# A decoder layer with routed experts: four weight staging buffers, refills issued by SyncE, and bias tables

## The diff under test

- `w_in` has four buffers, one for each buffer of the parts, and SyncE issues the refills, after the first row load of an expert: expert e asks for the weights of expert e + 4. The weights of experts 2 and 3 are loaded once `setup` is signalled, ahead of the cross stage's first context loads.
- `e_b1` has four slots; the first bias of expert e + 1 is copied to its slot at the start of expert e, and no drain stands around it.
- The second biases of all experts are loaded at once to one partition (in the place of the later half of `w_in`), split after attention into rows 0 and 32 of a table `b2_r` of 128 partitions, and TensorE takes a slice of it by the expert's number. Its product comes behind the first three of a block instead of ahead of them.

```diff
...
         rw = sb("rw", [P, CH, EXPERTS])
-        b2_in = sb("b2_in", [1, 2, DIM])
-        b2_r = [sb(f"b2_r{k}", [P, DIM], F32R) for k in range(4)]
+        b2_r = sb("b2_r", [P, EXPERTS, DIM], F32R)
         ones_r = sb("ones_r", [P, P], F32R)
...
         setup = step("setup", 6)
-        cleared = step("cleared", 8)
+        cleared = step("cleared", 5)
         warm = step("warm", 2)
...
-        w_in = sb("w_in", [P, 2, WN])
+        w_in = sb("w_in", [P, 4, WN])
+        b2_in = w_in[0:1, 2:4, :].rearrange("p a (e d) -> p (a e) d", d=DIM)
...
         e_xl = sb("e_xl", [P, 2, CH, ROWS], F32R)
-        e_b1 = sb("e_b1", [P, HC])
+        e_b1 = sb("e_b1", [P, 4, HC])
         e_h = sb("e_h", [P, HC, ROWS])
...
-        ld_w = [step(f"ld_w{u}", 48) for u in range(2)]
+        ld_w = [step(f"ld_w{u}", 32) for u in range(4)]
+        ld_b2 = step("ld_b2", 16)
+        b2_hi = step("b2_hi")
+        b1_s = step("b1_s")
         w_hi_s = step("w_hi_s", 4)
...
                              w2[bass.ds(e, 1)].rearrange("a (c p) n -> p (a c) n", p=P)).then_inc(ld_w[u].sem, 16)
-            engine.dma_start(b2_in[:, u], b2[bass.ds(e, 1)]).then_inc(ld_w[u].sem, 16)
...
-            load_w(sp, 0, 0)
-            load_w(sp, 1, 1)
+            sp.dma_start(b2_in, b2.rearrange("(a e) d -> a e d", a=1)).then_inc(ld_b2.sem, 16)
+            for e in range(2):
+                load_w(sp, e, e)
             sp.wait_ge(setup.sem, setup.at(0))
+            for e in (2, 3):
+                load_w(sp, e, e)
...
-            def expert(e, first, end, tail_follows):
+            def expert(e, u, first, end, tail_follows, refills):
                 if tail_follows:
...
                 load(first)
+                if refills:
+                    sp.wait_ge(w_lo_s.sem, w_lo_s.at(e))
+                    load_w(sp, e + 4, u)
                 with sp.If(end > first + 1):
...
                 for u in range(4):
-                    expert(4 * four + u, at[u], at[u + 1], tail_follows=not (last and u == 3))
+                    expert(4 * four + u, u, at[u], at[u + 1], tail_follows=not (last and u == 3), refills=not last)
...
                 if isinstance(i, int) and i == 4:
-                    for k in range(4):
-                        pool.memset(b2_r[k][:].bitcast(F32), 0.0).then_inc(cleared.sem, 1)
+                    pool.memset(b2_r[:].bitcast(F32), 0.0).then_inc(cleared.sem, 1)
                     pool.memset(gw_t[:], 0.0).then_inc(cleared.sem, 1)
...
                 dve.wait_ge(w_hi_s.sem, w_hi_s.at(e, quarter + 1))
-                if quarter == 0:
-                    dve.tensor_copy(b2_r[u][0:1, :], b2_in[:, u % 2])
-                if quarter == 1:
-                    dve.wait_ge(w_lo_s.sem, w_lo_s.at(e, 1))
-                    dve.tensor_tensor(b2_r[u][32:33, :], b2_in[:, u % 2], b2_r[u][0:1, :].bitcast(F32), ALU.subtract)
-                dve.tensor_tensor(w_lo[u][:, at], w_in[:, u % 2, at], w_hi[u][:, at].bitcast(F32), ALU.subtract
+                dve.tensor_tensor(w_lo[u][:, at], w_in[:, u, at], w_hi[u][:, at].bitcast(F32), ALU.subtract
                                   ).then_inc(w_lo_s.sem, 1)
...
             dve.wait_ge(cleared.sem, cleared.at(0))
+            dve.wait_ge(b2_hi.sem, b2_hi.at(0))
+            for half_ in range(2):
+                at = slice(half_ * EXPERTS // 2, (half_ + 1) * EXPERTS // 2)
+                dve.tensor_tensor(b2_r[32:33, at], b2_in[:, at], b2_r[0:1, at].bitcast(F32), ALU.subtract)
             dve.tensor_scalar(minus_bias[:], gate_bias[0:X_HEADS], -1.0, None, ALU.mult)
...
             skewed(act, PAIRS, 4, attention)
-
-            def split_w(e, u, half_of_e, quarters=range(4)):
-
-
-                act.wait_ge(ld_w[u % 2].sem, ld_w[u % 2].at(half_of_e))
+            act.wait_ge(ld_b2.sem, ld_b2.at(0))
+            act.copy(b2_r[0:1], b2_in).then_inc(b2_hi.sem, 1)
+
+            def split_w(e, u, four_of_e, quarters=range(4)):
+
+
+                act.wait_ge(ld_w[u].sem, ld_w[u].at(four_of_e))
                 for quarter in quarters:
                     at = slice(quarter * WN // 4, (quarter + 1) * WN // 4)
-                    act.copy(w_hi[u][:, at], w_in[:, u % 2, at]).then_inc(w_hi_s.sem, 1)
-
-            def refill(e, u):
-
-                act.wait_ge(w_lo_s.sem, w_lo_s.at(e))
-                load_w(act, e + 2, u % 2)
+                    act.copy(w_hi[u][:, at], w_in[:, u, at]).then_inc(w_hi_s.sem, 1)
...
                     split_w(i // 4, i // 4, 0, [i % 4])
-                if isinstance(i, int) and i == 6:
-                    refill(0, 0)
...
-            def hidden(i, m):
+            def hidden(i, u, m):
...
                     act.wait_ge(h_lo[m].sem, h_lo[m].at(i - 1))
-                act.activation(e_h[:, m], ps_hid[m], ACT.Gelu, bias=e_b1[:, m:m + 1]).then_inc(hidden_s[m].sem, 1)
+                act.activation(e_h[:, m], ps_hid[m], ACT.Gelu, bias=e_b1[:, u, m:m + 1]).then_inc(hidden_s[m].sem, 1)
...
-            def tile(i, split=None):
-
-                hidden(i, 0)
-                hidden(i, 1)
-                hidden(i, 2)
+            def tile(i, u, split=None):
+
+                for m in range(3):
+                    hidden(i, u, m)
                 rows(i + 1)
...
                     split_w(*split, [0])
-                hidden(i, 3)
+                hidden(i, u, 3)
                 for m in range(HC):
...
-            def expert(e, u, half_, first, end, splits, loads):
-                if loads:
-                    refill(e + 1, (u + 3) % 4)
-                act.drain()
-                act.copy(e_b1[:], b1_sb[:, bass.ds(e, 1)].rearrange("p a m -> p (a m)"))
-                act.drain()
-                tile(first, (e + 2, (u + 2) % 4, half_ + 1) if splits else None)
+            def expert(e, u, four_, first, end, splits, follows):
+                act.wait_ge(b1_s.sem, b1_s.at(e))
+                if follows:
+                    act.copy(e_b1[:, (u + 1) % 4], b1_sb[:, bass.ds(e + 1, 1)].rearrange("p a m -> p (a m)")
+                             ).then_inc(b1_s.sem, 1)
+                tile(first, u, (e + 2, (u + 2) % 4, four_ + (u + 2) // 4) if splits else None)
                 with act.If(end > first + 1):
                     with act.Fori(first + 1, end) as i:
-                        tile(i)
-
-            refill(1, 1)
+                        tile(i, u)
+
             act.wait_ge(ld_b1.sem, ld_b1.at(0))
+            act.copy(e_b1[:, 0], b1_sb[:, 0]).then_inc(b1_s.sem, 1)
             act.wait_ge(store.sem, store.at(SEQS - 1))
-            split_w(2, 2, 1)
+            split_w(2, 2, 0)
             act.wait_ge(tiling.sem, tiling.at(0))
...
                     begun = not (isinstance(four, int) and four == 0 and u == 0)
-                    expert(4 * four + u, u, 2 * four + u // 2, at[u], at[u + 1],
-                           splits=begun and (not last or u < 2), loads=begun and (not last or u == 0))
+                    expert(4 * four + u, u, four, at[u], at[u + 1],
+                           splits=begun and (not last or u < 2), follows=not (last and u == 3))
...
-            def downs(i, u, k, ms):
+            def downs(i, e, u, k, ms):
...
                         pe.wait_ge(y_out.sem, y_out.at(i + 1, k + 1))
-                        pe.matmul(ps_y[k], ones_r[:], b2_r[u][:], start=True, stop=False)
                     cols = slice(W1N + m * DIM, W1N + (m + 1) * DIM)
                     mm = products(ps_y[k], [((e_hh[:, m, rows_], e_hl[:, m, rows_]),
-                                             (w_hi[u][:, cols], w_lo[u][:, cols]))], False, m == HC - 1)
+                                             (w_hi[u][:, cols], w_lo[u][:, cols]))], m == 0, m == HC - 1)
+                    if m == 0:
+                        pe.matmul(ps_y[k], ones_r[:], b2_r[:, bass.ds(e, 1)].rearrange("p a d -> p (a d)"),
+                                  start=False, stop=False)
                     if k == BLOCKS - 1:
...
-            def tile(i, e, u, u_before):
+            def tile(i, e, u, e_before, u_before):
...
                 if has(i - 1):
-                    downs(i - 1, u_before, 0, (0, 1))
+                    downs(i - 1, e_before, u_before, 0, (0, 1))
                 ups(i, u, 2)
...
                 if has(i - 1):
-                    downs(i - 1, u_before, 0, (2, 3))
+                    downs(i - 1, e_before, u_before, 0, (2, 3))
                 ups(i, u, 3)
                 if has(i - 1):
-                    downs(i - 1, u_before, 1, range(HC))
+                    downs(i - 1, e_before, u_before, 1, range(HC))
...
             def expert(e, u, first, end):
-                tile(first, e, u, (u + 3) % 4)
+                tile(first, e, u, e - 1, (u + 3) % 4)
                 with pe.If(end > first + 1):
                     with pe.Fori(first + 1, end) as i:
-                        tile(i, e, u, u)
+                        tile(i, e, u, e, u)
...
             for k in range(BLOCKS):
```

(2 more changed lines are left out.)

## What the kernel has to compute

```python
x = x + attention(layernorm(x), Wq, Wk, Wv, Wo)                  # 32 sequences of 128 tokens, 256 wide
x = x + gated_cross(layernorm(x), ctx, ctx, Wi, Wf, gn)          # 8 heads
x = x + ffn(layernorm(x))                                        # routed experts, below

logits = h @ router_w + router_b                                 # 16 experts
topw, topi = top_k(softmax(logits), 4)
topw = topw / sum(topw)
combine = sum(one_hot(topi, 16) * topw[..., None], axis=2)
for e in range(16):                                              # w1: 256 x 512, w2: 512 x 256
    out += (gelu(h @ w1[e] + b1[e]) @ w2[e] + b2[e]) * combine[:, e, None]
```

## The kernel as it stood

| | value |
|---|---|
| median of 3 runs | 993.01 us (992.29 to 994.28) |
| the profiled execution | 993.94 us, its span 992.2 us |
| TensorE busy | 909.6 us, 92% |
| TensorE weight load busy | 854.8 us, 86% |
| VectorE busy | 650.2 us, 66% |
| ScalarE busy | 598.6 us, 60% |
| GpSimd busy | 435.5 us, 44% |
| queue of SyncE (q1) | 47.07 MB, 17.5% of the 16 engines' span |
| queue of ScalarE (q10) | 14.70 MB, 4.5% |
| software queue (q0) | 38.03 MB, 21.4% |
| HBM read, written | 52.82 MB, 46.92 MB |

### Its profile

How to read it: one execution, slowest core, us unless ns; L and a number is a source line. 1 busy time by engine, 2 the same in 40 slices (tenths; PEclk the granted TensorE clock), 3 DMA queues, 4 the chain that set the end, 5 groups by cost and what they waited for, 6 DMA issues and landing times.

```text
span 992.2 us, 26389 instructions
## 1 busy us (share of the span) xinstructions
PE 909.6 (92%) x7049; PEld 854.8 (86%) x7050; DVE 650.2 (66%) x2054; ACT 598.6 (60%) x1724; POOL 435.5 (44%) x593
## 2 busy tenths in 40 slices
PE   9999969999999999982869799979999999799995
PEld 6999958888888889871768799979999989799995
DVE  6777746888888888874255565556565565375553
ACT  4555536777767777762545566557665666475662
POOL 3111100255455455456134355544555555355555
PEclk9999988999999999985788999999999999999998
DMA  6400001243333333324466645665564765645554
GB/s 200 133 0 0 1 24 47 68 146 109 104 112 107 101 109 113 107 88 156 135 150 135 166 75 89 114 116 120 90 142 78 151 129 90 144 73 93 87 88 56
DMA packets 114737, 100.35 MB, mean 101 GB/s; under 512 B 31152, under 2 KB 106048, under 8 KB 114688
## 3 DMA queue, kind: packets, MB, share of 16 engines
q0 software_dynamic: 26976, 38.03, 21.4%
q1 hardware_dynamic: 76484, 47.07, 17.5%
q10 hardware_dynamic: 11228, 14.70, 4.5%
HBM read 52.82 MB, written 46.92 MB: 101 GB/s over the span
## 4 chain that ended last, share of the span: by engine, by line
PE 64%; DVE 9%; DMA 9%; issue 6%; ACT 3%; DVEq 3%; POOL 2%; SPq 1%; ACTq 1%; POOLq 0%
PE psum L1231 36%; DMA out_rows<-e_y,e_idx 8%; PE psum L1376 5%; PE psum L1372 3%; PE psum L1352 3%; PE psum L1418 2%; PE psum L1329 2%; PE psum L1325 2%; DVE w_parts L765 1%; PE psum L1296 1%; PE psum L1358 1%; DVE e_y L950 1%; PE psum L1340 1%; PE psum L1327 1%; PE psum L1241 1%
## 5 line engine op out<-in xcount | busy, mean ns | idle before, releaser
L1231 PE MATMUL psum<-e_xh,w_parts 128*128 (+1 forms) x1152 | 248.8, 289 | 28.1 <-DVE e_xl L936 20.1
L613 POOL DMA_INDIRECT out_rows<-e_y,e_idx x144 | 237.2, 1647 | 59.4 <-issue 56.5
L1231 PEld LDWEIGHTS psum<-e_xh,w_parts 128*128 128x128 f32 x1152 | 197.7, 195 | 31.8 <-issue 31.8
L1231 PE MATMUL psum<-w_parts,e_hh 128*128 128x256 f32 x1152 | 218.9, 285 | 1.3 <-DVE e_hl L942 1.3
L1166 ACT ACTIVATE e_h<-psum,e_b 128x256 f32<-128x256 f32 x288 | 133.1, 475 | 132.5 <-PE psum L1231 116.2
L1231 PEld LDWEIGHTS psum<-w_parts,e_hh 128*128 128x128 f32 x1152 | 177.0, 190 | 2.2 <-DVE e_hl L942 2.1
L1231 PE MATMUL psum<-e_xl,w_parts 128*128 (+1 forms) x576 | 165.1, 287 | 0.0
L1231 PE MATMUL psum<-w_parts,e_hl 128*128 128x256 f32 x576 | 161.0, 279 | 0.0
L600 POOL DMA_INDIRECT routed_rows<-pay,r_dst x128 | 125.4, 980 | 45.5 <-issue 44.6
L936 DVE TENSOR_TENSOR e_xl<-psum,e_xh 128x512 f32 (+1 forms) x73 | 50.4, 691 | 139.8 <-ACT e_xh L1159 139.8
L612 POOL TENSOR_TENSOR tick<-half 1x1 f32 (+1 forms) x144 | 43.3, 300 | 198.9 <-DVE e_y L950 178.7
(11 more groups left out here) (198 smaller groups left out, 1823.0 us busy)
## 6 DMA issues: line engine op xcount, KB each, us to landing
xt_rows<-routed_rows SPq DMA_DIRECT2D x73, 256.0 KB
w_in<-w ACTq DMA_DIRECT2D x28, 512.0 KB
routed_rows<-pad SPq DMA_DIRECT2D x16, 288.0 KB, 2.9
res<-x SPq DMA_DIRECT2D x16, 256.0 KB, 2.8
c_t<-ctx_t SPq DMA_DIRECT2D x32, 128.0 KB
c_x<-ctx_t SPq DMA_DIRECT2D x128, 32.0 KB
out_rows<-res SPq DMA_DIRECT2D x32, 128.0 KB
xt_meta<-routed_rows SPq DMA_DIRECT2D x73, 32.0 KB
```

Of the source, the lines that this page charges most:

```text
L613: pool.indirect_dma_start(out, bass.IndirectOffsetOnAxis(ap=e_idx[k][:], axis=0), e_y[k][:], None, compute_op=ALU.add).then_inc(added[k].s ...
L1231: mm = pe.matmul(out_, a, b, start=(first and n == 0), stop=(last and n == len(todo) - 1))
```

## Forecast, written ahead of the run

TensorE was taken to bound the kernel where the change acts. 20 us gained from ScalarE's relief less 11 lost to the transition and row loads left 9 net: 984 us, range 973 to 997.

## Timing with the edit

New time over old: 1.0065, so slower.

The changed kernel took 1000.26 us, the median of 10 runs (997.02 to 1005.97), beside 994.61 us (990.78 to 998.59, 10 runs) for the kernel before. The ratio is 1.0065 with a 95% interval of 1.0046 to 1.0084: slower by 0.65%, or about 6.5 us, where 984 us had been forecast. The profiled execution spans 999.3 us, 7.1 us more than the 992.2 us of before. Two executions far outside the rest, one of 4861.13 us of the kernel before and one of 1760.69 us of the kernel with refills issued by ScalarE, are left out of the ratios.

The account below looks back on a forecast made before the run.

Parts of the forecast that it names:

- the subtractions of the bias table: Between attention and cross stage: two VectorE subtractions of about 2.5 us each ahead of setup's last work, 5 us lost.
- TensorE bounds the expert stage: Expert stage: TensorE sets the time, an undisturbed tile repeating every 6.33 us, 72 such tiles making 456 us.
- some 50 us are lost there: Between first tile and tail: some 50 of roughly 505 us lost, mostly at changes of expert.
- ScalarE's relief: Changes of expert: ScalarE without three weight transfers and drains around the bias copy, 20 us gained.
- The run of short experts: Places in the expert stage where late ScalarE work delays gelu: 8 us expected back.
- the other changes: Nine other changes of expert: about 1.3 us expected back at each.
- the clearest place: Among short experts: split ends at 503.87, ScalarE, idle 7.56 us with three issues, copies the bias at 505.52, then begins gelu.
- Row loads queued behind 1 MB refills: Expert stage, SyncE's queue: row loads waiting behind weight refills may cost 1 us more.
- The transition: Between attention and cross stage: 5 us for bias-table subtractions and about 5 us for context loads behind 2.1 MB of weights.
- The sum: Whole kernel: 20 us gained, 11 lost, 9 net, giving 984 us.
- The rival that was named: Expert stage: late gelu only covered scatter and row-load waits; 5 us back against 12 lost, 1000 us; slower given 0.19.

## Looking back

### Why the prediction was wrong

**The main cause.** The kernel became 0.65% slower (1000.26 against 994.61 us) because the change put weight transfers into SyncE's queue ahead of small loads that TensorE waits for, twice: 2.1 MB ahead of the first context loads of the cross stage, and 1 MB ahead of the next row load at every refill. The first cost 5.4 us, the second 8.4 us by the medians and 12.2 us by the length of the expert stage in one profile each. Some 5 us more, forecast as such, go to the subtractions of the bias table ahead of the cross stage. With both weight transfers taken out of the way, weights of experts 2 and 3 loaded at the end of the cross stage and refills issued by ScalarE, and the rest of the change kept, the subtractions too, the kernel took 984.61 us: 15.7 us less than the changed kernel, and 8.0 us less than the kernel before, which took 992.57 us beside it (ratio 0.9919, 0.9903 to 0.9936).

**TensorE bounds the expert stage, and some 50 us are lost there, mostly at changes of expert.** This holds: tiles that wait for nothing changed by only some hundredths of a us from run to run, and what was won or lost lies nearly all around the changes of expert.

**ScalarE's relief gives 20 us.** Too high by a quarter, and hidden in the result. With the refills in ScalarE's queue and nothing else altered in the changed kernel, the stage, from the first time that TensorE turned a tile's rows to the last, lasted 485.47 us against 500.73 us before: 15.3 us. The run of short experts between the fourth and the thirteenth turn alone fell from 82.52 to 67.85 us, 14.7 us where 8 were forecast; the other changes gave hardly anything where 12 were forecast. In the changed kernel itself that run still took 73.63 us.

The relief is also of another kind than was named. The forecast put ScalarE's idle time down to its three issues and the drains. In that run ScalarE still issues two transfers an expert and keeps the gain, so issuing was not the main cost. At the clearest place of the kernel before, ScalarE had been idle since 497.97 us and began its first issue only when VectorE's split of the weights ended, at 503.87 us:

```profile
503.89 0.38 ACTq L443 DMA_DIRECT2D w_in<-w  x1
```

5.9 of the 7.56 us were that wait, which the two further staging buffers took away; the three issues and the drains were the rest. No run takes the drains out alone.

**Row loads queued behind 1 MB refills may cost 1 us.** This is the step that failed. They cost 8.4 us by the medians (1000.26 us with refills issued by SyncE, 991.82 us by ScalarE), and 12.2 us in the profiled executions, where the stage lasted 497.69 and 485.47 us; such a length is good to some 3 us. The mechanism had been named and its size taken from nothing. The rows to size it from were in the trace of before: at 740.91 us SyncE issued a row load whose tile TensorE turned at 747.41 us, and at 755.05 us one turned at 760.16 us. So a row load leaves some 5 to 6.5 us before it is needed. It cannot leave much earlier, since `xt_rows` is one buffer: the load of 755.05 us follows TensorE's turn of the tile before at 753.69 us, and the meta load of that tile, for which SyncE waits too. The rows, SyncE's and then TensorE's:

```profile
740.91 0.37 SPq L520 DMA_DIRECT2D xt_rows<-routed_rows  x1
...
755.05 0.37 SPq L520 DMA_DIRECT2D xt_rows<-routed_rows  x1
```

```profile
747.41 0.60 PE L1418 MATMUL psum<-cst,xt_rows 128*128 128x128 f32 x4
...
753.69 0.60 PE L1418 MATMUL psum<-cst,xt_rows 128*128 128x128 f32 x4
...
760.16 0.60 PE L1418 MATMUL psum<-cst,xt_rows 128*128 128x128 f32 x4
```

A megabyte at the 271 GB/s that the forecast used itself takes 3.9 us; the tile turned at 561.58 us in the changed kernel had its load issued at 554.76 us, and TensorE stood idle for 3.61 us. With only small transfers in the weights' place the same tile was turned 4.45 us after its load's issue, without a wait.

**It is mainly the queue, not the traffic nor SyncE's time.** The same refills from ScalarE's queue took the kernel to 991.82 us. Two transfers of 256 bytes left at SyncE's place, with its wait and its issues, and the weights still in ScalarE's queue, left it at 992.77 us. Refills that left close ahead of a row load point the same way: of 12 that left within 3 us ahead of one in SyncE's queue, 8 were followed by a wait of TensorE, 9.0 us in all; of 18 in ScalarE's queue, in three profiles, 3 were, 1.1 us in all. ScalarE's refills also left at other moments, and that part was not separated. The Trainium skill, page "DMA: Bandwidth & Descriptors", section on queues, rings and completion order, says that each issuing queue has a ring of its own on every DMA engine, that a ring's descriptors are consumed in order, and that a DMA engine takes turns between the rings it has work for; the runs agree (row-load waits from 460 us on of 26.1 us with the weights in the same queue, 17.9 us with them in another). The same page, in its section on issuing engines, says that issuing from several engines saves only the time of issue; here the two differ, since moving the weights to another queue won 8.4 us while keeping SyncE's issues cost only 1.0 us, and the measurement decides.

**The transition costs 10 us.** Right: the expert stage started 10.4 us later, the first gate product 11.2 us (159.89 against 148.68 us). Right also in its parts. With the weights of experts 2 and 3 moved behind the context loads the time fell by 5.4 us to 994.88 us, where 5 us had been forecast for them. The table's two subtractions took 4.48 us of VectorE, where 5 us had been forecast. Splitting them over the first four steps of the cross stage, on top of that, brought 1.4 us in the medians (993.43 us) and 0.4 us at the start of the expert stage: the lead of 4.6 us at the first gate product was down to 0.3 us at the fifth. VectorE had no room for them at either place.

**The sum.** Forecast, in us: 20 gained, 11 lost with the row loads counted in, 9 net. In the profiled executions: 15.3 us gained by ScalarE's relief, 12.2 lost to the order in the queue (both taken from the run with ScalarE's refills), 10.4 lost at the transition, 7.3 lost net, and the span grew by 7.1 us. With 12.2 in place of 1 for the row loads the forecast would have been 995.2 us, still within its range; with 15.3 in place of 20 as well it is 999.9 us. The rival that was named (1000 us, since late gelu covers scatter and row-load waits, so that only 5 us come back) hit the time by another mechanism: 15.3 us came back once the weights were out of the row loads' way. Part of it may still be so. GpSimd's waits for the indirect adds rose from 20.1 to 45.0 us and stayed at 44.5 us in the kernel of 984.61 us; whether they keep back the missing 5 us was not tried.

**Left open.** A tile that waits for nothing takes 6.35 us in the changed kernel and mostly 6.32 us before. Some 45 such tiles make about 1.5 us. The difference is not the same everywhere: some tiles went from 6.27 to 6.34 us, others took 6.36 us in both kernels. Reading the table by a fixed slice in place of the expert's number left it at 6.35 us. Whether the place of the bias product makes it was not tried.

### What to carry to other kernels

Before a large transfer is moved to another engine's queue, look at what is issued behind it there, and measure from issue to need: a load that is needed 5 us after its issue, and takes most of that itself, has no room for the 4 us of a large one ahead of it. A prefetch that has a whole stage of time must not be the first thing in a queue; put it behind the loads that start the stage. And price a copy on one partition by its length: 4096 elements on one partition cost VectorE 4.48 us, and moving the pieces into the next stage did not give the time back.

### What the runs showed of the hardware

- The same 12.6 MB of loads cost the expert stage 17.4 us in the queue of the row loads and 5.2 us in ScalarE's queue, over a run without them (497.69, 485.47 and 480.24 us in one profile each; by the medians of the whole kernel 14.9 and 6.5 us).
- ScalarE copied 4096 fp32 elements of one partition in 3.60 us, and 128 partitions of 512 in 0.62 us; the estimate from the shorter one had been 5 us.
- VectorE subtracted 2048 fp32 elements on one partition in 2.24 us and 1024 in 1.22 us.
